# Cross attention: a projection block of the next batch in every unit, and expert weights scaled by a constant

**Profiler page.** How to read it: one execution, slowest core, us unless ns; L and a number is a source line. 1 busy time by engine, 2 the same in 40 slices (tenths; PEclk the granted TensorE clock), 3 DMA queues, 4 the chain that set the end, 5 groups by cost and what they waited for, 6 DMA issues and landing times.

```text
span 764.0 us, 16417 instructions
## 1 busy us (share of the span) xinstructions
PE 610.3 (80%) x5410; PEld 423.2 (55%) x5410; DVE 559.0 (73%) x1888; ACT 444.2 (58%) x1224; POOL 487.1 (64%) x517
## 2 busy tenths in 40 slices
PE   0248997469788776789799889899998889999970
PEld 0014666246566554466477667677785446666640
DVE  5999758967877999877478758777875755555545
ACT  4923633049678652666556676686683537766640
POOL 1050755239989895398769859876743247777750
PEclk9867998699999999999899999999999999999995
DMA  9500130125555262023502342241251923333327
GB/s 305 207 1 1 39 127 1 56 82 167 166 165 165 84 202 89 1 54 59 96 18 56 59 81 43 42 78 22 57 180 30 401 60 101 108 108 107 104 89 275
DMA packets 80394, 78.04 MB, mean 102 GB/s; under 512 B 49280, under 2 KB 70528, under 8 KB 79680
## 3 DMA queue, kind: packets, MB, share of 16 engines
q1 hardware_dynamic: 74720, 62.30, 27.9%
q0 software_dynamic: 4512, 12.71, 5.7%
q10 hardware_dynamic: 1088, 2.10, 0.8%
HBM read 47.53 MB, written 18.55 MB: 86 GB/s over the span
## 4 chain that ended last, share of the span: by engine, by line
PE 42%; DVE 22%; POOL 14%; ACT 10%; issue 8%; DMA 3%; SPq 0%; ACTq 0%; DVEq 0%; POOLq 0%
PE ps L2251 8%; PE ps L1929 6%; PE ps L2274 4%; ACT arena L1102 4%; PE ps L2151 4%; POOL arena L867 3%; PE ps L2134 3%; PE ps L2167 3%; ACT arena L1010 3%; POOL arena L861 2%; PE ps L1894 2%; PE ps L1986 2%; POOL arena L802 1%; PE ps L2263 1%; PE ps L2226 1%
## 5 line engine op out<-in xcount | busy, mean ns | idle before, releaser
L867 POOL TENSOR_TENSOR arena<-arena,tiny 128x512 f32<-128x512 f32 x64 | 95.3, 1488 | 57.9 <-DVE tiny L1619 57.7
L1102 ACT ACTIVATE arena<-arena,tiny 128x128 f32<-128x128 f32 (+1 forms) x256 | 112.5, 443 | 0.5
L1607 DVE CUSTOM_DVE_ANT_0 arena<-ps,causal 128x128 f32<-128x128 f32 (+1 forms) x256 | 75.9, 353 | 14.7 <-issue 14.7
L2251 PE MATMUL ps<-arena 128*128 (+1 forms) x282 | 68.7, 380 | 0.7 <-issue 0.4
L1929 PE MATMUL ps<-arena,xt_hi 128*128 128x512 f16 x192 | 58.1, 384 | 8.8 <-ACT arena L1062 6.5
L902 POOL DMA_INDIRECT arena<-h_store,arena x47 | 45.8, 974 | 29.9 <-DVE arena L1746 15.8
L2151 PE MATMUL ps<-arena 128*64 128x128 f32 x768 | 56.1, 280 | 10.4 <-DVE arena L1623 5.7
L1615 DVE COPY arena<-ps 128x512 f32<-128x512 f32 x64 | 44.2, 691 | 26.8 <-PE ps L2134 24.2
L1760 DVE SCALAR_TENSOR_TENSOR ps<-ps,arena 128x256 f32<-128x256 f32 x47 | 20.3, 433 | 53.8 <-ACT arena L1166 53.8
L908 POOL DMA_INDIRECT y_store<-arena x47 | 46.4, 987 | 19.0 <-issue 11.6
L1010 ACT ACTIVATE arena<-arena 128x256 f32<-128x256 f32 x128 | 54.7, 509 | 2.7 <-DVE arena L1508 2.4
(11 more groups left out here) (313 smaller groups left out, 1729.6 us busy)
## 6 DMA issues: line engine op xcount, KB each, us to landing
e_store<-arena SPq DMA_DIRECT2D x13, 768.0 KB, 4.3
arena<-e_store SPq DMA_DIRECT2D x13, 768.0 KB, 9.1
work<-w_dram SPq DMA_DIRECT2D x27, 256.0 KB, 4.6
xn<-w_dram SPq DMA_DIRECT2D x21, 256.0 KB, 4.6
arena<-w_gate_up_t_dram SPq DMA_DIRECT2D x2, 1024.0 KB, 9.1
arena<-wq_dram SPq DMA_DIRECT2D x2, 1024.0 KB, 8.1
arena<-wo_dram SPq DMA_DIRECT2D x2, 1024.0 KB, 5.4
arena<-y_store SPq DMA_DIRECT2D x4, 512.0 KB, 8.9
```

The costliest lines, as they stand in the source:

```text
L867: nc.gpsimd.tensor_tensor(p, p, arec[:, u % 4, :].unsqueeze(2).broadcast_to([P, GH, L]), ALU.mult)\
L1102: nc.scalar.activation(p, p, ACT.Exp, bias=anm[:, u % 4, h:h + 1], scale=-1.0, accum_out=asum[:, u % 4, h:h + 1]).then_inc(a_exp, 1)
L1607: last = nc.vector.tensor_tensor_reduce(ap_[u % 4][:, h, 0:L], head_scores(u, h), causal[:, S - L:S], 1.0, 3.4e38, ALU.add, ALU.min, anm[: ...
L2251: last = mm(ps[:, 2 + i % 2, :], xg[:, i % 2, x_half * KB + k, :], weights(hidden_weights(slot, w_half, k), i), start=(n == 0), stop=(n == 5))
```

**Starting point.**

| what | before |
|---|---|
| time, median of 3 runs | 768.54 us (766.11 to 772.21) |
| the profiled execution: its own time, its span | 766.18 us, 764.0 us |
| PE busy (matmul) | 610.3 us, 80% |
| DVE busy (VectorE) | 559.0 us, 73% |
| POOL busy (GpSimd) | 487.1 us, 64% |
| ACT busy (ScalarE) | 444.2 us, 58% |
| chain that ended last, by engine | PE 42%, DVE 22%, POOL 14%, ACT 10%, issue 8%, DMA 3% |

**Task.**

```python
q = _w8a8_linear(x, wq, bq)                   # int8-rounded x and wq
k = cond @ wk.T + bk
v = cond @ wv.T + bv
scores = einsum('bhnd,bhld->bhnl', q, k) * inv_sqrt_d + mask[:, None]
o = einsum('bhnl,bhld->bhnd', softmax(scores), v)
x = x + _w8a8_linear(o, wo, bo)               # int8-rounded o and wo
...                                           # self attention, then the routed experts:
h = _rms(x, ff_ln_w)
y = (silu(h @ w1[e]) * (h @ w3[e])) @ w2[e]   # 4 of 16 experts per token
```

**Change tried.** Each of the first 24 units projects one query or key block of the next batch (alternately) into bank 7, and the block is read and split in the unit after it; all key blocks are copied by ScalarE. The values of all units go to bank 6; the fourth unit of a batch projects the values of the next batch into it, and the sixth and eighth unit turn back and normalise the outputs of the batch before. For that the projected values and the copied outputs have two buffers each. The loops over batches on TensorE and ScalarE are unrolled. GpSimd multiplies the experts' weights by a constant in one operation instead of three, splits the first expert ahead of the first keys, and then three per batch, with the low halves of the next batch's keys between them. ff_ln_w is multiplied in later, in the normalisation ahead of the experts (`rms_scale`), as a row that is loaded over the values' bias. The diff, cut to its core:

```diff
-CUT_WITH = (3, 3, 3, 4)
+CUT_WITH = (3, 3, 3, 3)
...
-        xv = c1([TB, XH, SLOT], F32)
-        xot = c1([TB, XG, P], F32)
+        xv, xot = (list(both) for both in zip(*((c1([TB, XH, SLOT], F32), c1([TB, XG, P], F32)) for _ in range(2))))
...
-            return n % 2 if n < STORED else 1
+            return (n + 1) % 2 if n < STORED else 1
...
+        SEEN = B * XU
+        def block_bank(b, g, kind):
+            if b:
+                return ps[:, 7, 0:S]
+            return ps[:, 2 * kind + g // 2, g % 2 * S:g % 2 * S + S]
+        def block_read_at(n):
+            if n and (n - 1) // XU < B - 1:
+                b, i = (n - 1) // XU, (n - 1) % XU
+                return b + 1, i // 2, i % 2
+            return None
+        def sixth_bank_at(n):
+            b, i = n // XU, n % XU
+            if i == 3 and b < B - 1:
+                return "values", b + 1, None
+            if i in (5, 7) and 0 < b < B:
+                return "back", b - 1, i // 2 - 2
+            return None
+        def back_bank(b, t):
+            return ps[:, 6 if b < B - 1 else 4 + t, :]
...
             sp.dma_start(mask, a["mask"].rearrange("b (t p) l -> p b t l", p=P)).then_inc(xw_loaded, 16)
+            load_expert(sp, a, 0)
             sp.wait_ge(src_ready, 4)
-            for n in range(2):
-                load_expert(sp, a, n)
+            load_expert(sp, a, 1)
             for n in range(STORED):
                 sp.wait_ge(e_cut_ready, n + 1)
                 sp.dma_start(e_store[CUT_ORDER[n]], e_cut[n % 2]).then_inc(e_kept[n % 2], 16)
-                if n + 2 <= STORED:
+                if n + 2 < STORED:
                     load_expert(sp, a, n + 2)
+            load_expert(sp, a, STORED)
...
+            sp.wait_ge(xv_ready, TB * B)
+            sp.dma_start(bv[:, :], a["ff_ln_row"].partition_broadcast(P)).then_inc(const_loaded, 16)
...
-            def cross_k_lo(b):
-                for g in range(XG):
-                    if g < 2:
-                        pool.wait_ge(xk_y, b * 2 + g + 1)
-                    else:
-                        pool.wait_ge(xk_y2, b * 2 + g - 1)
-                    nc.gpsimd.tensor_tensor(kl[:, g, :], ky[:, g, :], kh[:, g, :], ALU.subtract).then_inc(xk_ready, 1)
+            def cross_k_lo(b, g):
+                pool.wait_ge(xk_y, b * XG + g + 1)
+                nc.gpsimd.tensor_tensor(kl[:, g, :], ky[:, g, :], kh[:, g, :], ALU.subtract).then_inc(xk_ready, 1)
...
             def scaled_weights(n, dst):
-                parts = dst.rearrange("p (k c) -> p k c", k=KB)
-                src = e_raw[raw_buffer(n)].rearrange("p (k c) -> p k c", k=KB)
-                for k in range(KB):
-                    nc.gpsimd.tensor_scalar(parts[:, k, 0:2 * D], src[:, k, 0:2 * D], ff_ln_w[:, k:k + 1], WS,
-                                            ALU.mult, ALU.mult)
-                return nc.gpsimd.tensor_scalar(parts[:, :, 2 * D:], src[:, :, 2 * D:], WS, 1.0, ALU.mult, ALU.mult)
+                return nc.gpsimd.tensor_scalar(dst, e_raw[raw_buffer(n)], WS, 1.0, ALU.mult, ALU.mult)
...
+            def cut_expert(n):
+                cut_hi(n)
+                cut_scaled(n)
+                cut_lo(n)
+            pool.wait_ge(src_ready, 4)
+            cut_expert(0)
+            for g in range(XG):
+                cross_k_lo(0, g)
             for b in range(B):
-                if b:
-                    pool.wait_ge(x_scores, b * XU)
-                cross_k_lo(b)
                 if b == B - 1:
                     for t in range(T):
                         nc.gpsimd.tensor_tensor(x[:, t, :], x[:, t, :], bo[:, :], ALU.add).then_inc(pool_added, 1)
-                for n in range(sum(CUT_WITH[:b]), sum(CUT_WITH[:b + 1])):
-                    cut_hi(n)
-                    cut_scaled(n)
-                    cut_lo(n)
+                for j in range(CUT_WITH[b]):
+                    cut_expert(1 + sum(CUT_WITH[:b]) + j)
+                    if b + 1 < B:
+                        cross_k_lo(b + 1, j)
+                if b + 1 < B:
+                    cross_k_lo(b + 1, XG - 1)
...
+            def block_hi(b, g, kind):
+                n = b * XG + g
+                dst, bias, scale, signal, used = ((kh, bk, 1.0 / (WS * WS), xk_h, xk_ready) if kind else
+                                                  (qh, bq4, -0.25 / WS, xq_h, xq_ready))
+                if b:
+                    act.wait_ge(xk_proj if kind else xq_proj, n + 1)
+                    act.wait_ge(used, n - XG + 1)
+                else:
+                    act.wait_ge(xk_proj if kind else xq_proj, g // 2 * 2 + 2)
+                nc.scalar.activation(dst[:, g, :], block_bank(b, g, kind), ACT.Identity, bias=bias[:, g:g + 1],
+                                     scale=scale).then_inc(signal, 1)
+                if kind:
+                    nc.scalar.activation(ky[:, g, :], block_bank(b, g, kind), ACT.Identity, bias=bias[:, g:g + 1],
+                                         scale=scale).then_inc(xk_y, 1)
...
+            def pt_second(n):
+                act.wait_ge(x_pt_trans, n + 1)
+                if n >= 2:
+                    act.wait_ge(x_o, n - 1)
+                nc.scalar.activation(xpt[:, n % 2, 1, :], ps[:, 5, :], ACT.Copy).then_inc(x_pt2, 1)
+            def output(n):
+                b, u = n // XU, n % XU
+                act.wait_ge(x_o, n + 1)
+                if b >= 2 and u == 0:
+                    act.wait_ge(x_turned_back, (b - 1) * TB)
+                nc.scalar.activation(xot[b % 2][:, u % TB, u // TB, :], ps[:, 6, 0:P], ACT.Copy)\
+                    .then_inc(x_o_read, 1)
+            for g in range(XG):
+                block_hi(0, g, 0)
+            for g in range(XG):
+                block_hi(0, g, 1)
+            for n in range(SEEN + 4):
+                if n >= 4:
+                    output(n - 4)
+                if block_read_at(n):
+                    block_hi(*block_read_at(n))
+                if 2 <= n < SEEN + 2:
+                    pt_second(n - 2)
+                if n < SEEN:
+                    exponentials(n)
...
                 for t in range(T):
-                    last = nc.vector.tensor_scalar(work[:, t, :], xn[:, t, :], rstd2[:, t:t + 1], None, ALU.mult)
+                    last = nc.vector.scalar_tensor_tensor(work[:, t, :], xn[:, t, :], rstd2[:, t:t + 1], bv[:, :],
+                                                          ALU.mult, ALU.mult)
...
+            def block_q(b, g):
+                vec.wait_ge(xq_h, b * XG + g + 1 if b else g // 2 * 2 + 2)
+                nc.vector.tensor_scalar(qy[:, g, :], block_bank(b, g, 0), -0.25 / WS, bq4[:, g:g + 1],
+                                        ALU.mult, ALU.add).then_inc(xq_y, 1)
+            def block_q_halves(b, g):
+                vec.wait_ge(xq_y, b * XG + g + 1)
+                nc.vector.scalar_tensor_tensor(qs[:, g, :], qh[:, g, :], neg_dup[:, 0:1], qy[:, g, :],
+                                               ALU.mult, ALU.add).then_inc(xq_ready, 1)
...
+            def normalise_back(b, t):
+                vec.wait_ge(x_turned_back, b * TB + t + 1)
+                o = back_bank(b, t).rearrange("p (h d) -> p h d", d=SLOT)
+                nc.vector.reciprocal(xrec[:, t, :].unsqueeze(2), o[:, :, XD:XD + 1]).then_inc(x_rec, 1)
+                vec.wait_ge(x_rec, b * TB + t + 1)
+                nc.vector.tensor_tensor(work[:, b * TB + t, :].rearrange("p (h d) -> p h d", d=XD), o[:, :, 0:XD],
+                                        xrec[:, t, :].unsqueeze(2).broadcast_to([P, XH, XD]), ALU.mult).then_inc(x_normed, 1)
+            for g in range(XG):
+                block_q(0, g)
+                block_q_halves(0, g)
+            for n in range(SEEN + 2):
+                b, i = n // XU, n % XU
+                if n < SEEN:
+                    mask_and_max(n)
+                if n == 0:
+                    cross_v(0)
+                side = sixth_bank_at(n)
+                if side and side[0] == "values":
+                    cross_v(side[1])
+                elif side:
+                    normalise_back(*side[1:])
+                at = block_read_at(n)
+                if at and at[2] == 0:
+                    block_q(*at[:2])
+                if n >= 2:
+                    pt_first(n - 2)
+                if at and at[2] == 0:
+                    block_q_halves(*at[:2])
+                if n == SEEN - 1:
+                    o_maximum(0)
+                if n == SEEN:
+                    o_scale(0)
+                    o_scaled(0, 2)
+            o_scaled(2, TC)
+            o_rounded(0)
+            for t in range(TB):
+                normalise_back(B - 1, t)
...
+            def project_block(b, g, kind):
+                slots = slice(g * P, (g + 1) * P)
+                if kind:
+                    products(block_bank(b, g, kind),
+                             [((xwk_hi[:, k, slots], xwk_lo[:, k, slots]), (ct_hi[:, b, k, :], ct_lo[:, b, k, :]))
```

(233 more changed lines are left out.)

12 lines of the change are left out of this document (2 added, 10 removed).

**Effect.** Run time went down by 1.0%.

The changed kernel takes 760.52 us (median of 6 runs, 759.47 to 765.59) against 769.32 us before (6 runs beside them); the ratio is 0.9896 with a 95% interval of 0.9867 to 0.9924. The prediction was 759.5 us. The profiled execution of the changed kernel took 759.6 us, its span is 757.4 us, 6.6 us less than that of before. The medians differ by more, 8.8 us: the profiled execution of before (766.18 us) was one of the fastest of its kernel, so the two traces account for 6.6 us only.

The account below looks back on a forecast made before the run. The prediction took ScalarE and VectorE to bound the cross attention, with engines waiting on one another around each change of batch. Sum: 768.5 - 6 (interleaving) - 4 (GpSimd) + 1.2 (row of weights), about 759.5 us, range 752 to 768.

Parts of the forecast that it names:

- The interleaved units: Cross attention: spreading the next batch's chain cuts 29.7 to 27.4 us per batch; three batches save about 7 us, last loses 1.
- The units themselves: Cross attention: key-block units 3.1 us on ScalarE, query-block units 3.5 us on VectorE, four of each, plus 1 us for values.
- The slower case of the forecast: Cross attention: engines take turns over shared banks, 4.0 us a unit, 32 us a batch, some 773 us; slower by over 1%: 0.08.
- GpSimd out of VectorE's way: Quantisation after the attention: GpSimd ends near the attention's end, about ten 128x256 operations save 0.4 us each, 4 us.
- The row of weights in the normalisation: Normalisation with the row: a tensor operand makes eight operations an estimated 0.42 us instead of 0.27 us, costing 1.2 us.

**Why the prediction was right in its time and wrong in its parts.**

The time came out 1 us from the forecast, and that is luck in part. The main cause of the gain isn't the interleaving, which the sum had as its larger term, but GpSimd's part: with GpSimd's change alone (weights scaled by a constant in one operation, one expert ahead, the row of weights in the later normalisation) the kernel took 761.53 us, a ratio of 0.9912 to before, with the interleaving and the row alone 767.55 us, a ratio of 0.9988 whose interval (0.9964 to 1.0013) holds no change at all, and with all of it 760.52 us, 0.9896. The forecast had 6 us for the interleaving and 4 less 1.2 us for GpSimd's part with the row; by the medians the interleaving with the row gave 1.4 us and GpSimd's part with the row 7.4 us, so an error in one made up for an error in the other.

**The interleaved units, forecast 7 us less and 1 us of it given back: the step that failed.** The forecast set a batch of 29.7 us before against 27.4 us after, three times. The time after came out near it: 28.2, 27.9 and 27.6 us. The time before was misread. Only the second and third batch took 29.7 and 29.3 us; the first took 27.2 us, since the values' projection and the turns back of a batch run behind the next batch's first maximum, and the first batch has none before it: its first two units took 4.3 us, those of the second and third batch 7.7 and 7.6. Three batches so gave back 2.7 us, not 7, and the last one took 1.2 us of it, as forecast; 1.4 us remained between the first and the last unit. A stretch measured between two changes of batch was multiplied by three where it occurred twice.

**The units themselves: near in sum by errors that cancel.** Units with a key block were put at 3.1 us and those with a query block at 3.5 us; they take 2.7 and 3.3. The values were put at 1 us a batch; the three units of a middle batch that also project the values or turn outputs back cost 3.5 to 3.8 us together beyond plain units with a query block. In them TensorE waits 0.9 to 1.3 us until ScalarE has read the one bank that the values, the projection and the turns back share, and ScalarE then waits for TensorE's turns. That these waits are the whole cause wasn't shown: with this side work moved behind the turns TensorE waited 1.0 to 1.8 us for VectorE's read of the same bank instead, and the kernel took 764.82 us. The slower case of the forecast, engines taking turns at 4.0 us in every unit, was met in the seven such units of the first three batches (4.2 to 5.0 us) and in the first two of all (4.4 and 4.1 us), not in the others. The first batch has only one unit with side work, but its first three units took 12.0 us where such units later take 8.7.

**GpSimd out of VectorE's way, forecast 4 us: the cause was right, and shown.** From the last unit's maximum to GpSimd's inverse root for the second half of the tokens, behind the quantisation and projection of the attention's output, the kernel takes 23.1 us instead of 27.3. GpSimd's last stored split ends 10.0 us behind that maximum instead of 20.1, and four 128x256 operations of VectorE take 1.14 us instead of 2.73, four others 0.90 instead of 2.67, 0.40 and 0.44 us less each. With GpSimd kept busy beside them by eight more operations, and nothing else changed, the same stretch took 30.6 us and the kernel 768.70 us, as much as before the change. That its size came out, 4.2 us, is luck again: with GpSimd's change alone the stretch is 5.7 us shorter, and with the interleaving 1.5 us of it are lost again, 1.1 of them because outputs that the last unit turns back are normalised ahead of the quantisation. Which part of GpSimd's change did more wasn't tried; in the last batch four splits of about 7.9 us became three of 6.9. The Trainium skill, "SBUF — State Buffer", section "Who interferes with whom", has a rule for this: a VectorE operation in a two-port mode and a GpSimd operation share a pair of ports, and the second to come is blocked until the first has ended. The trace agrees in the main: beside GpSimd operations of 1.57 us a VectorE operation of 0.28 us takes 1.23 to 1.46 us, beside operations of 0.68 us it takes 0.65 to 0.68. Four operations of 0.23 us took 0.85 us each beside the long ones, so not each of them waited for a whole operation of GpSimd.

**The row of weights in the normalisation, forecast 1.2 us: right.** Its eight operations take 3.26 us instead of 2.19, 1.1 us more; from the root that they wait for to the end the kernel is 1.4 us longer.

**Left out of the sum: the self attention.** Three experts are split there by GpSimd, which stands on the chain of waits; six scalings take one operation of 1.47 us each instead of three of 1.96 us together. From the second half's inverse root to the root ahead of the experts the kernel takes 291.8 us instead of 293.0. In four profiled executions with the one operation it took 290.8 to 291.8 us, in the one with the interleaving alone, which keeps three, 292.4.

The 1.2 us less ahead of the first unit is not put down to the change: that stretch took 167.0 to 174.5 us in six profiled executions, and the longest was that of the run with eight operations added, whose instructions up to there are the changed kernel's. TensorE's mean granted clock from 148 to 156 us was 0.81 of full speed in the changed kernel's execution, 0.60 in that of before, and 0.50 and 0.71 with GpSimd's part and the interleaving alone.

**What to carry to other kernels.**

Count how often a stretch occurs before multiplying what it loses: the first and last pass of a loop have other neighbours, and windows cut at the same instruction of each pass show it. When an engine's work off the chain gets shorter, look at where it ends and what else runs there: here its earlier end was worth more than the rearrangement that the change was made around. Work moved into idle places of a pipeline brings its handovers along, and where a buffer goes from engine to engine, another order of the same work can expose another of them, as it did here.

**What the runs showed of the hardware.**

The size of the interference was not expected. Beside GpSimd operations that followed every 1.57 us, VectorE operations of 0.28 us took 1.23 to 1.46 us and those of 0.23 us took 0.85 us, so that some 12 us of added GpSimd work, which nothing waited for, made the kernel 8 us longer (768.70 us against the changed kernel's 760.52). GpSimd itself hardly slowed: nine of its operations took 14.13 us in a row, 1.57 us each, against 1.47 us for a single one.
